# Last attention: squares on ScalarE, division ahead of scaling; masked attentions: early masks and an early query

**Profiler page.** The page is one execution under the profiler, slowest core; times in us unless marked ns, Lnnn a source line. Parts: engine busy times, 40 slices in busy tenths (PEclk is TensorE's granted clock), DMA queues, the critical chain, the costliest instruction groups (busy, mean ns, idle before and its releaser), DMA issues. The chain is left out here.

```text
span 3032.3 us, 67869 instructions
## 1 busy us (share of the span) xinstructions
PE 2532.5 (84%) x22988; PEld 1946.9 (64%) x22988; DVE 2112.1 (70%) x3999; ACT 1605.4 (53%) x4063; POOL 351.5 (12%) x812
## 2 busy tenths in 40 slices
PE   2788878787878748997999997999857777799998
PEld 1555656565556545665999995666425556699997
DVE  4999999999999867887111115888778887533333
ACT  2566666666666416775344433777117775344443
POOL 0000000000000001112000000111015554000000
PEclk9898989898888869997999998999779998899999
DMA  2000000000000000000000000000000000000001
GB/s 86 2 3 2 3 2 3 2 3 2 3 2 2 1 0 9 9 9 17 8 14 7 14 0 5 9 8 8 0 6 14 16 14 14 4 10 10 10 10 31
DMA packets 41609, 28.04 MB, mean 9 GB/s; under 512 B 8528, under 2 KB 37712, under 8 KB 41424
## 3 DMA queue, kind: packets, MB, share of 16 engines
q1 hardware_dynamic: 41552, 27.29, 3.1%
HBM read 25.18 MB, written 2.10 MB: 9 GB/s over the span
## 5 line engine op out<-in xcount | busy, mean ns | idle before, releaser
L1074 ACT ACTIVATE attention_space<-pb,nmax 128x128 f32<-128x128 f32 x2048 | 570.7, 413 | 187.5 <-DVE nmax L1408 127.0
L1742 DVE SCALAR_TENSOR_TENSOR X<-pb,expert_space,X 128x128 f32<-128x128 f32 x768 | 216.2, 344 | 586.3 <-PE pb L940 585.7
L1249 ACT ACTIVATE expert_space<-pb,expert_space 128x512 f32<-128x512 f32 x512 | 323.8, 687 | 469.9 <-PE pb L929 443.1
L634 PE MATMUL pb<-cst,attention_space 128*128 128x128 f32 x2048 | 372.6, 312 | 170.8 <-ACT attention_space L1074 166.6
L940 PEld LDWEIGHTS pb<-expert_space 128*128 128x128 f32 x4096 | 484.6, 192 | 32.9 <-DVE X L1742 18.6
L940 PE MATMUL pb<-expert_space 128*128 128x128 f32 x4096 | 486.2, 276 | 18.9 <-ACT expert_space L1249 18.9
L1353 DVE COPY_PREDICATED attention_space<-attention_space 128x1552 f32<-128x1552 uint8 (+2 forms) x192 | 447.8, 2332 | 7.5 <-DVE attention_space L1344 1.7
L634 PEld LDWEIGHTS pb<-cst,attention_space 128*128 128x128 f32 x2048 | 251.1, 156 | 258.9 <-ACT attention_space L1074 234.3
L929 PE MATMUL pb<-XTs,w1s 128*128 128x512 f32 x1536 | 396.7, 403 | 1.0 <-POOL w1s L488 1.0
L929 PEld LDWEIGHTS pb<-XTs,w1s 128*128 128x128 f32 x1536 | 278.4, 190 | 52.8 <-issue 1.9
L1408 DVE TENSOR_REDUCE nmax<-pb 128x4 f32<-128x512 f32 x384 | 238.5, 684 | 73.1 <-PE pb L675 68.1
(11 more groups left out here) (223 smaller groups left out, 3764.9 us busy)
## 6 DMA issues: line engine op xcount, KB each, us to landing
ctxb<-ctx_t SPq DMA_DIRECT2D x128, 64.0 KB, 1.7
expert_space<-f_w SPq DMA_DIRECT2D x16, 256.0 KB, 2.8
expert_space<-f_w SPq DMA_DIRECT2D x32, 128.0 KB, 2.1
ctxv<-ctx_t SPq DMA_DIRECT2D x32, 64.0 KB, 1.7
out<-X SPq DMA_DIRECT2D x1, 2048.0 KB, 8.7
wat<-attn_w SPq DMA_DIRECT2D x1, 1024.0 KB
attention_space<-iota_in SPq DMA_DIRECT2D x1, 516.0 KB
wf<-f_w SPq DMA_DIRECT2D x1, 512.0 KB
```

Source lines behind the costliest of these rows:

```text
L634: t = nc.tensor.transpose(pbank[4 + r % 2][:, j * S:(j + 1) * S], prob[:, QH * r + j, :], ident)
L1074: e = nc.scalar.activation(prob[:, h, :], src, ACT.Exp, bias=nmax[:, h:h + 1])
L1249: nc.scalar.activation(hT[g % 2][:, c, :], pbank[(g * nch + c) % H_BANKS][:, :], ACT.Gelu, bias=b1b[p][:, c:c + 1]).then_inc(e_gelu, 1)
L1742: a = V.scalar_tensor_tensor(X[:, b, :], pbank[4 + g % Y_BANKS][:, t * D:(t + 1) * D], WGT[:, bass.ds(2 * pair + (b * n + p), 1)], X[:, b, ...
```

**Old kernel.**

- time, median of 3 runs: 3034.64 us (3032.17 to 3036.59)
- the profiled execution's own time: 3034.4 us
- its span, first to last instruction: 3032.3 us
- masked attentions, first to last scores of the loop: 1153.1 to 1362.1 and 1885.7 to 2087.2 us
- last attention, first to last scaling of the heads: 2258.2 to 2539.2 us

**Computes.**

```python
# layers 1 and 2, 16 heads of 8 features
scores = jnp.einsum('bhqd,bhkd->bhqk', q, k) * scale
scores = jnp.where(m, scores, -1e9)          # layer 2: finfo.min, two masks
att = jax.nn.softmax(scores, axis=-1)
x = x + jnp.einsum('bhqk,bhkd->bhqd', att, v) @ Wo + bo
...
# layer 3
def layernorm(x, g, b):                      # over the 8 features of a head
    mu = jnp.mean(x, axis=-1, keepdims=True)
    var = jnp.mean(jnp.square(x - mu), axis=-1, keepdims=True)
    return (x - mu) * jax.lax.rsqrt(var + EPS) * g + b
q, k = layernorm(q, ln_g, ln_b) * SCALE, layernorm(k, ln_g, ln_b)
```

**Patch.** For the masked attentions: the mask matmuls of quads 0 to 2 of tile k + 2 are issued each behind the turn of the same quad of tile k + 1, and open the bank; the scores then close it. Only quad 3 has its mask behind its score. `project_qv(k + 2)` is put ahead of the outputs, and ScalarE's `leave_query(k + 2)` ahead of all exponentials. A new semaphore `qk_used` (last score issued) takes the place of the last mask's for the readers of query and keys. The scores wait on one exponential count instead of four.

For the last attention: ScalarE squares the heads (`square_heads`), between the values' exit and its second copy. Epsilon and -0.5 are one VectorE operation, and the first guess is made from its result, so the seed differs. VectorE divides for k before it scales the heads of k + 2; it copies the heads of k + 3 out before the addition to `X`, and does sums and first guess at the end of the body.

```diff
-QK_STEPS = 6
+QK_STEPS = 4
-ROOT_SEED = 1597463007.0
+ROOT_SEED = 1597463007.0 - 2.0 ** 22 - 2.0 ** 30
...
+                def hide_keys(k, r, opens):
+                    if opens:
+                        pe.wait_ge(exp_done[r], n0 + k)
+                    pe.wait_ge(hideb_ready, n0 - B + k + 1)
+                    return nc.tensor.matmul(pbank[r], hider[:], hideb[:].unsqueeze(1).broadcast_to([128, QH, S]),
+                                            start=opens, stop=not opens)
                 def hidden_scores(k):
                     pe.wait_ge(q_ready, n0 + k + 1)
                     pe.wait_ge(k4_ready, n0 + k + 1)
+                    pe.wait_ge(exp_done[QUADS - 1], n0 + k)
                     for r in range(QUADS):
-                        pe.wait_ge(exp_done[r], n0 + k)
-                    for r in range(QUADS):
+                        last = r == QUADS - 1
                         q = slice(32 * r, 32 * r + 32)
-                        nc.tensor.matmul(pbank[r], qT[q, :], k4[q, :, :].rearrange("p j s -> p (j s)"), start=True, stop=False)
-                    pe.wait_ge(hideb_ready, n0 - B + k + 1)
-                    for r in range(QUADS):
-                        nc.tensor.matmul(pbank[r], hider[:], hideb[:].unsqueeze(1).broadcast_to([128, QH, S]),
-                                         start=False, stop=True).then_inc(s_mm[r], 1)
+                        nc.tensor.matmul(pbank[r], qT[q, :], k4[q, :, :].rearrange("p j s -> p (j s)"),
+                                         start=last, stop=not last).then_inc(qk_used if last else s_mm[r], 1)
+                    hide_keys(k, QUADS - 1, False).then_inc(s_mm[QUADS - 1], 1)
...
                         if left > 1:
                             hidden_scores(k + 1)
+                        if left > 2:
+                            project_qv(k + 2)
                         if not first:
                             pe.wait_ge(k4_ready, n0 + min(k + 2, B) if isinstance(k, int) else n0 + k + 2)
-                            pe.wait_ge(xT_copied, n0 + min(k + 3, B) if isinstance(k, int) else n0 + k + 3)
                             outputs(k)
                             denominators(k)
-                        if left > 1:
-                            turn(k + 1, 0)
-                        if left > 2:
-                            project_qv(k + 2)
-                        if left > 1:
-                            turn(k + 1, 1)
+                        for r in range(2):
+                            if left > 1:
+                                turn(k + 1, r)
+                            if left > 2:
+                                hide_keys(k + 2, r, True)
...
                             turn(k + 1, 2)
+                        if left > 2:
+                            hide_keys(k + 2, 2, True)
+                        if left > 1:
                             turn(k + 1, 3)
...
+                def square_heads(k):
+                    act.wait_ge(qk_step, QK_STEPS * k + 1)
+                    nc.scalar.activation(qk_s[:], qk_c[:], ACT.Square).then_inc(qk_squared, 1)
                 def leave_query(k):
                     act.wait_ge(qv_mm, n0 - B + k + 1)
-                    act.wait_ge(s_mm[QUADS - 1], n0 + k)
+                    act.wait_ge(qk_used, n0 - B + k)
...
-                        if left > 1:
-                            for r in range(QUADS - 1):
-                                exponentiate(k + 1, r)
                         if left > 2:
                             leave_query(k + 2)
                         if left > 1:
-                            exponentiate(k + 1, QUADS - 1)
+                            for r in range(QUADS):
+                                exponentiate(k + 1, r)
                             copy_turned(k + 1, 2)
...
                             leave_values(k + 2)
+                        if left > 3:
+                            square_heads(k + 3)
                         if left > 1:
                             copy_turned(k + 1, 3)
...
+                def leave_heads(k):
+                    dve.wait_ge(qkv_mm, n0 + k + 1)
+                    V.tensor_copy(qk_c[:], p_qk7).then_inc(qk_step, 1)
                 def head_norms(k):
-                    dve.wait_ge(qkv_mm, n0 + k + 1)
-                    step(1, V.tensor_copy(qk_c[:], p_qk7))
-                    step(2, V.tensor_tensor(qk_s[:], qk_c[:], qk_c[:], ALU.mult))
-                    step(3, V.tensor_reduce(qk_t[:, 0, :], by8(qk_s[:]), AX, ALU.add))
-                    step(4, V.tensor_scalar(qk_t[:, 0, :], qk_t[:, 0, :], HD * EPS, None, ALU.add))
-                    V.tensor_scalar(qk_t[:, 2, :], qk_t[:, 0, :], -0.5, None, ALU.mult).then_inc(qk_step, 1)
-                    V.tensor_scalar(qk_t[:, 1, :].bitcast(I32), qk_t[:, 0, :].bitcast(I32), -0.5, ROOT_SEED, ALU.mult, ALU.add)\
+                    dve.wait_ge(qk_squared, k + 1)
+                    step(2, V.tensor_reduce(qk_t[:, 0, :], qk_s[:].rearrange("p (h d) -> p h d", d=HD), AX, ALU.add))
+                    step(3, V.tensor_scalar(qk_t[:, 2, :], qk_t[:, 0, :], HD * EPS, -0.5, ALU.add, ALU.mult))
+                    V.tensor_scalar(qk_t[:, 1, :].bitcast(I32), qk_t[:, 2, :].bitcast(I32), -0.5, ROOT_SEED, ALU.mult, ALU.add)\
                         .then_inc(qk_step, 1)
...
+                        if not first:
+                            divide(k)
                         if left > 2:
                             scale_heads(k + 2)
-                        if not first:
-                            divide(k)
                         if left > 1:
                             copy_turned(k + 1, 0)
                             copy_turned(k + 1, 1)
                         if left > 3:
-                            dve.wait_ge(qkv_mm, n0 + k + 4)
+                            leave_heads(k + 3)
                         if not first:
                             residual(k)
-                        if left > 3:
-                            head_norms(k + 3)
-                        if not first:
                             sums(k)
                         if left > 4:
                             tokens(k + 4)
+                        if left > 3:
+                            head_norms(k + 3)
```

More of the change, by code:

```diff
@@ L234, in bass_decoder_stack @@
         hideb_ready = sem("hideb_ready")
+        qk_used = sem("qk_used")
         tab_mm = sem("tab_mm")
@@ L252, in bass_decoder_stack @@
         qk_scaled = sem("qk_scaled")
+        qk_squared = sem("qk_squared")
         kl_ready = sem("kl_ready")
@@ L705, in attention @@
                     turn_tokens7(1)
+                    for r in range(QUADS - 1):
+                        hide_keys(0, r, True)
                     def body(k, left=5, first=False):
@@ L710, in body @@
                             hidden_scores(k + 1)
+                        if left > 2:
+                            project_qv(k + 2)
                         if not first:
                             pe.wait_ge(k4_ready, n0 + min(k + 2, B) if isinstance(k, int) else n0 + k + 2)
-                            pe.wait_ge(xT_copied, n0 + min(k + 3, B) if isinstance(k, int) else n0 + k + 3)
                             outputs(k)
                             denominators(k)
-                        if left > 1:
-                            turn(k + 1, 0)
-                        if left > 2:
-                            project_qv(k + 2)
-                        if left > 1:
-                            turn(k + 1, 1)
-                        if first:
-                            pe.wait_ge(xT_copied, n0 + 2)
-                        else:
+                        for r in range(2):
[4 more added lines that the diff above has]
+                        if not first:
                             project7(k)
@@ L1184, in attention @@
                     leave_tokens(0)
+                    square_heads(0)
                     leave_tokens(1)
                     leave_both(0)
+                    square_heads(1)
                     leave_values(0)
@@ L1419, in leave_keys @@
                     dve.wait_ge(qkv_mm, n0 + k + 1)
-                    dve.wait_ge(s_mm[QUADS - 1], n0 + k)
+                    dve.wait_ge(qk_used, n0 - B + k)
                     V.scalar_tensor_tensor(k4, under(p_k7, QH), cols[:, 2 * l + 1:2 * l + 2], over(smask[:, l, :], S),
                                            ALU.add, ALU.mult).then_inc(k4_ready, 1)
+                def leave_heads(k):
+                    dve.wait_ge(qkv_mm, n0 + k + 1)
+                    V.tensor_copy(qk_c[:], p_qk7).then_inc(qk_step, 1)
                 def head_norms(k):
@@ L1428, in step @@
                         dve.wait_ge(qk_step, QK_STEPS * k + n)
-                    def by8(ap):
-                        return ap.rearrange("p (h d) -> p h d", d=HD)
-                    dve.wait_ge(qkv_mm, n0 + k + 1)
-                    step(1, V.tensor_copy(qk_c[:], p_qk7))
```

(11 more changed lines are left out.)

**Effect.** Run time stayed within half a per cent, down by 0.39%.

| | before | changed kernel |
|---|---|---|
| time, median | 3034.64 us (9 runs, 3032.17 to 3037.05) | 3022.56 us (9 runs, 3021.0 to 3025.13) |
| ratio | | 0.9961, 95% interval 0.9951 to 0.9971 |
| the profiled execution's own time | 3034.4 us | 3021.0 us |
| its span | 3032.3 us | 3019.0 us |
| first masked attention | 260.2 us | 251.4 us |

The kernel became 0.39% faster, where 0.65% was forecast. A stage is taken here from one reciprocal of the statistics (L1323 before, L1340 after) to the next; the stages that the change doesn't touch differ by 0.1 us in sum, though singly by up to 2.5 (the experts of layer 1, 464.7 before and 467.2 after). The masked stages gave 17.4 us together instead of 22.2, and the last attention took 4.3 instead of 2.8.

What follows compares the result with a forecast made beforehand. The prediction took rings of dependences to bound the loops, 7.74 us a masked turn and 9.06 in the last attention. From 3034.4 us, masked stages give -22.2 and the last attention +2.8: 3015.0, range 3004 to 3034.

Steps and rivals of the forecast that it cites:

- Sign and range: Whole kernel: faster (under 3028.6 us) at 0.76, forecast 3015.0 us, range 3004 to 3034 at 81%.
- Masked loops: Two loops of 28 turns: 0.25 from reordering plus 0.11 from fewer waits, 0.36 us a turn, 20.2 us together.
- the dropped waits: Masked loops, fourth turn to next scores: dropping three of four exponential waits takes 0.11 us off 0.89.
- Entry and unrolled tail: Masked stages outside the loops: four tiles of 0.25 us gained per stage, 2.0 us in all.
- rings A and B: Last attention, scaling to scaling: A through ScalarE's square 9.19 us, B through maxima and division 9.11, against today's 9.06.
- Rival 1: Last attention: VectorE's work is the bound, so removed work gains 0.8 us a turn, 22 us, giving 2990; 9%.
- the predicted 2.8 us: Last attention: 28 turns at 0.13 longer, +3.6 us, taken as +2.8 since tail turns and prologue shed a small operation.
- The rule of the Trainium skill on the square: Last attention: multiplications belong on VectorE; with the square there ring A is about 9.3 us, the stage staying about equal.
- Rivals 2, 3 and 4: 2: masked gain eaten, about 3031, 17%; 3: table load per square, about 3051, 5%; 4: type-change gaps, about 3085, 5%.
- rival 4: Masked loops: the idle 0.76 us ahead of masks is the type change, six gaps a turn, about 3085 us; 5%.

Runs made afterwards that it cites:

- early_masks: Changed kernel with the query and its projection back in their old places, the masks of quads 0 to 2 still early: 3012.1 us, ratio 0.9941 to before.
- entry_order: Changed kernel, but the first body of each masked attention takes the query out late again, as before: 3013.7 us, ratio 0.9942 to before.
- best_entry: early_masks with ring_short's last attention, first three masks issued right behind the first key projection at the masked entries: 2981.0 us, ratio 0.9827 to before.
- division_behind: Changed kernel, but VectorE scales the heads ahead of the division again in the last attention: 3022.8 us, ratio 0.9968 to before.
- square_early: Changed kernel, but ScalarE squares the heads right behind quad 3's exponentials in the last attention: 3015.6 us, ratio 0.9944 to before.
- last_filled: Kernel before with only the last attention's change, plus eight useless transposes in TensorE's wait for the scaled heads: 3036.6 us, ratio 1.0011 to before.
- ring_short: Changed kernel with square behind quad 3's exponentials, scaling ahead of division, sums and first guess ahead of statistics and tokens: 2997.8 us, ratio 0.9883 to before.
- square_on_vector: ring_short with the square on VectorE, between the addition to X and the sums, none on ScalarE: 3002.8 us, ratio 0.9899 to before.

**Why the prediction was right or wrong.**

- Sign and range: right. The time, 3022.56, lies in the range, 7.6 above the 3015.0. Of this 4.8 lie in the masked stages and 1.5 in the last attention; the median is 1.6 above the profiled execution.
- Masked loops: the pair of edits came out near the working, 0.42 a turn against 0.36, and the link positions agree within 0.03 (maximum at 1.16 instead of 1.14, query out 2.03 as predicted, fourth turn 6.57 instead of 6.60). From there to the next scores it is 0.75, where 0.89 - 0.11 was forecast; that the dropped waits gave this was not tried alone. But the working credited the early query with the 0.25 between two exponentials. early_masks shows it to cost 0.14 a turn (7.32 - 7.18): the step compared the query's exit with the first exponential of the kernel before (1263.81), not with the one that early masks alone would allow (1263.45).
- Failed: "Entry and unrolled tail ... I give them four tiles of 0.25 per stage, 2.0". The three unrolled tiles at the end did gain 0.26 to 0.29 each, but the entry lost: the first division came 21.5 us after the reciprocal of the statistics instead of 18.2, and in the second masked stage 22.0 instead of 18.2, so 3.3 and 3.8 were lost. The entry was not followed link by link as the loop was. entry_order shows 2.7 and 2.6 of it to be the early query there, with the table load behind its wait and the clock's fall behind TensorE's. That the masks ahead of the first scores cost the rest was not tried alone, though best_entry shows their place to matter.
- Last attention: rings A and B as predicted, 9.14 against 9.19 and 9.11, and no gain from less VectorE work; division_behind and square_early show one ring right behind the other. Rival 1 is out. What the sum lacked is the clock: the prediction named the wait for the scaled heads as something VectorE loses, not as something that lets TensorE's clock fall. In the profiled execution that is 2.6 us in two turns (10.48 + 10.37 - 2 x 9.14). The other parts of the 4.3 are the period, 2.4, and the first long turn, 1.4 (11.33 against 9.92, at the lower clock in both), less 2.1 at the stage's start and end, where the fall in the tail of the kernel before is gone. last_filled, without falls behind the first long turn, comes to the predicted 2.8 us, partly by luck, since the 1.4 and the tail, neither forecast, cancel.
- The rule of the Trainium skill on the square: the prediction said the stage stays by either engine. In the better order it does nearly, at 8.61 and 8.53; in the order of the change, for which it was said, it was not tried.
- Rivals 2, 3 and 4: the outputs start 1.84 behind the scores, not 2.04 as before, so the gain was not eaten; no table load for the square; and single masks between turns leave no gap, the pass of the fourth turn follows the mask's by 0.21. The 0.76 of the earlier trace rows that rival 4 reads as a gap is idle time of the weight loads alone, while the scores still run: the masks' first pass starts at 1262.57, before the scores end at 1262.64.

**What to carry to other kernels.**

An edit that pays in a loop's turn is to be followed through the first turn too: there a table load or the lower clock may stand exactly where the edit puts its wait. When two edits are made together, work out each alone; here one of them paid for the other. Where a ring bounds a loop, list the rings with their lengths: the gain comes only when the last one of nearly equal length is cut as well.

**What the runs showed of the hardware that was not expected.**

- A wait of 1.7 us for TensorE in a turn of 9.1 let the granted clock fall from 1.00 to 0.50 for about 3 us in some turns, at 0.6 to 1.1 us each, and executions of one kernel spread by 19 us; with the wait at 0.9 (before, ring_short), or filled to that, no turn of the loop behind the entry showed it in the profiled executions, nor did any in square_early at 1.60 to 1.68. Work that nobody needs can pay there.
- VectorE's square of 128x256 took 0.63 us where GpSimd's addition to `xpb` began 0.11 us ahead of it (kernel before, 2398.00), and 0.41 to 0.42 where that began 0.27 behind its start (square_on_vector). No run changed only that, so the cause is argued, not shown.
